# Cross-attention with an image prompt: another order of the work in an iteration, value rows loaded in pieces, and the last chunk's keys issued by SP

## The chip, the core and the metric

The kernel runs on one core of a Trainium2 chip. Five engines work side by side and wait for each other only through semaphores: PE (matrix products), DVE and POOL (element-wise work and reductions), ACT (exponentials and copies) and SP, which here does nothing but issue DMA transfers. ACT issues transfers too, so there are two DMA queues: q1 is SP's and q10 is ACT's. The metric is the device time of one execution in microseconds (us), lower is better. The median of three runs of the kernel before is 553.94 us (551.46 to 557.03). The execution that was profiled took 551.7 us, and its trace spans 549.9 us.

## The reference

16 batch items, each with 256 queries of 320 channels, 77 text tokens and 43 image tokens of 512 channels, and 20 heads of 16 channels:

```python
q = x @ Wq;  k = text @ Wk;  v = text @ Wv;  ki = ip @ Wk_ip;  vi = ip @ Wv_ip
text_out   = softmax(q_h k_h^T * scale) v_h                     # per head, 77 text tokens
text_probs = softmax(q k^T * scale)                             # all heads together
sem        = ((text_probs @ text) @ ip^T) * scale               # 256 x 43, the same for all heads
ip_probs   = softmax(q_h ki_h^T * scale + 0.5 * sem) * spatial_mask
out        = (text_out + ip_probs vi_h) @ Wout + bout + x
```

## The kernel before

Batch items go in 8 pairs. Keys, values and some products of tokens are made at the start and in iteration 0. Then iteration i (0 to 9) works on four pairs at once, a step of the chain for each: pair i+1 gets its queries, its text softmax and its semantic term (called `nxt` in the code), pair i its first pass of scores, which only finds the maxima (`cur`), pair i-1 its second pass, the exponentials and the products with the values (`old`), and pair i-2 its projection and output (`fin`). Each iteration has ten steps s = 0 to 9, and every engine's function `iteration` writes down by hand what it does in which step. So the order of each engine's instructions is fixed in the program, and an engine that waits holds up all that is written behind.

The names that matter here:

- `rows(i, r)` on PE (L446) is one of ten units of the first pass: eight products of queries and keys and two of the semantic term into the PSUM tiles SQ, about 0.6 us of PE. `row_max` on DVE (L836) reduces each unit to maxima (two instructions, L847). There is one SQ buffer, so `rows(r)` waits until DVE has reduced unit r-1 (`need(pe, sq_max, UNITS * p + r)`, L454). Units 0 to 3 use the first eight heads (chunk 0), 4 to 7 the next eight (chunk 1), 8 and 9 the last four (chunk 2).
- `columns(i-1, s)` on PE (L476) makes the logits of two heads in the tiles ST, ACT takes their exponential (L707) into the buffers `pt`, and `value_products` (L494) multiplies those with ones (NZ) and with the values (NU). `reciprocals` on ACT and `normalise` on DVE follow for every second step.
- Queries and keys of the passes lie in `qpack` and `kpack`, which are filled by transfers inside the SBUF: six slots per chunk, a transfer of 16 partitions each (two per slot in chunk 2). SP issues `pack_keys` and `pack_queries` for chunks 0 and 1 of pair i+1 and the queries of chunk 2 of pair i. The twelve key transfers of chunk 2 (`pack_last_keys`, L611) are issued by ACT, two in each of the steps 1 to 6 of iteration i, and `rows(i, 8)`, which is in step 7, waits for all twelve.
- ACT also issues, in step 2, `load_queries` (x of pair i+2) and `load_values` (L646): the values of pair i from DRAM, 77 text rows and 43 image rows of 2,560 bytes for each of the two items, four transfers in all, between the key transfers.
- SP moves the normalised heads into another partition layout (`regroup`, L260), POOL adds mask and sum (`hidden`), and `project` on PE (L520) makes the output of pair i-2 in two halves. SP loads x of pair i-2 once more (L294, `xr`), POOL adds the bias to it (`residual`, four instructions, L955), DVE adds the projection (`output`, L866), and SP writes it out (L309).
- At the iteration's end PE transposes the maxima (`maxima_T`, L467), ACT copies them (`maxima_out`) and SP sends them to four partitions of `qpack` (`maxima_rows`, L256); `columns` of the next iteration wait for that.

Of the kernel before, what the change touches and what calls it, by code (L numbers as in the profile page):

```python
# [48 lines left out]


ROWS_BEFORE = {0: 0, 1: 1, 2: 3, 3: 4, 4: 5, 5: 6, 6: 7, 7: 8, 8: 9}
ROWS_AFTER = {1: 2}


L_AT, T_AT, S_AT, PROJECT_AT = 2, 4, 5, (7, 8)
# [18 lines left out]
def xattn_kernel(nc, xT, xr, ctxt, ctxi, fside, wq, wk, wkip, wv, wout, bout, cf, cb, krows, out):  # L74
    ctx = ExitStack()
    with ctx:
# [36 lines left out]
        pt = [[space[0:TOK, Q2 * (2 * i + u):Q2 * (2 * i + u + 1)] for u in range(2)] for i in range(2)]  # L113
        at = 4 * Q2
# [6 lines left out]
        hs = space[:, at:at + 5 * S].rearrange("p (b q) -> p b q", b=5)  # L121
        at += 5 * S
# [12 lines left out]
        v_sb = [[sb(f"v_sb{i}{u}", [TOK, 2 * C], F32) for u in range(2)] for i in range(2)]  # L135
# [85 lines left out]
        def _(sp):  # L221
# [16 lines left out]
            def pack_queries(p, c):  # L238
                need(sp, q_low, 3 * p + c + 1)
                for s in range(SLOTS):  # L240
# [37 lines left out]
            def iteration(i):  # L278
                cur, old, fin, nxt = kinds(i)
                if fin:  # L280
                    regroup(i - 2, 1)
                if cur:
                    need(sp, st_mm, 20 * (i - 1))
                    pack_queries(i, 2)
                    semantic_row(i)
                if fin:
                    regroup(i - 2, 2)
                if i == 2:
                    sp.wait_ge(v_mm, V_ALL)
                    for slot in range(4):  # L290
                        sp.wait_ge(d_vw[slot], 16 * (5 if slot < 2 else 3))
# [24 lines left out]
        def _(pe):  # L316
            def queries(p):

                need(pe, d_xT, 16 * p)
                need(pe, mT_done, p - 1)  # L320
# [88 lines left out]
            def text_logits(p):  # L409

                need(pe, q_rs, 3 * p + 3)
                need(pe, q_low, 3 * p + 3)
                need(pe, k_low, 3 * (p // 2) + 3)
                for c in range(2):
                    for u in range(2):
                        at = TOK2 * p + TOK * u + TEXT[u][0]
                        for t in range(2):
                            cols = slice(S * u + P * t, S * u + P * (t + 1))
                            for a, b in zip(Q_PART, K_PART):
                                pe.matmul(PJ[u][:, T * t:T * (t + 1)], q01[:, c, a, cols], kp01[:, c, b, at:at + T],  # L420
                                          start=(c == 0 and t == 0 and a + b == 0), stop=False, skip_group_check=True)
                for t in range(2):
# [8 lines left out]
            def text_probs_T(p):  # L431
                need(pe, l_normed, p + 1)
                for t in range(TILES):
# [3 lines left out]
            def semantic(p):  # L437
                need(pe, pT_done, p + 1)
                need(pe, l_exped, p + 1)
# [6 lines left out]
            def rows(p, r):  # L446

                u, t0, c = unit(r)
                if r == 0:
                    need(pe, s_pack, p + 1)  # L450
                if r in (0, 4, 8):
# [15 lines left out]
            def maxima_T(p, fin, nxt):  # L467
                need(pe, m_split, p + 1)
                need(pe, o_done, TILES * (p - 2) + 3 if fin else 0)
                need(pe, pT_done, p + 2 if nxt else 0)  # L470
                for t in range(TILES):
                    mm = pe.transpose(PJ[0].bitcast(BF16)[0:4 * H, P * t:P * (t + 1)],
# [21 lines left out]
            def value_products(p, s):  # L494

                m, b = divmod(s, 2)
                at = slice(S * b, S * (b + 1))
                need(pe, exped, 20 * p + 2 * s + 2)
                if b == 0:
                    need(pe, ln_done, 5 * p + m)  # L500
                for u in range(2):
                    for j in range(2):
                        g = 2 * u + j
                        mm = pe.matmul(NZ[32 * g:32 * (g + 1), at], ones[u], pt[s % 2][u][:, S * j:S * (j + 1)],  # L504
                                       start=(b == 0), stop=True, skip_group_check=True)
                mm.then_inc(z_mm, 1)
                if s == 0:
                    need(pe, d_v[p % 2], 64 * (p // 2 + 1))
                if b == 0:
                    need(pe, nu_done, 5 * p + m)  # L510
                for u in range(2):
                    for j in range(2):
                        g, h = 2 * u + j, 2 * s + j
                        mm = pe.matmul(NU[32 * g:32 * (g + 1), at],  # L514
                                       v_sb[p % 2][u][:, 2 * D * h:2 * D * (h + 1)],
                                       pt[s % 2][u][:, S * j:S * (j + 1)],
                                       start=(b == 0), stop=True, skip_group_check=True)
                mm.then_inc(pv_mm, 1)

            def project(p, t, nxt):  # L520

                if t == 0:
                    need(pe, hs_done, 3 * p + 3)
                    need(pe, d_wout, 16)
                    need(pe, pT_done, min(p + 4, PAIRS))
                    need(pe, s_rest, min(p + 4, PAIRS))
                    need(pe, mT_done, min(p + 2, PAIRS))
                    need(pe, o_done, TILES * p)
                else:
                    need(pe, o_done, TILES * p + 2)  # L530
                for kb in range(5):
                    for u in range(2):
                        half = slice(64 * u, 64 * (u + 1))
                        mm = pe.matmul(PJ[u][:, 0:C], hs[half, kb, P * t:P * (t + 1)], wout_sb[half, kb, :],  # L534
# [13 lines left out]
            for item in START:  # L548
# [5 lines left out]
                elif item == "T":  # L554
                    pe.wait_ge(d_cf, 32)
                    text_probs_T(0)
                elif item == "S":
                    semantic(0)
# [3 lines left out]
            def iteration(i):  # L562
                cur, old, fin, nxt = kinds(i)
                for s in range(STEPS):
                    if s == 0:
                        if nxt:
                            queries(i + 1)
                        if fin:
                            value_products(i - 2, 8)
                            value_products(i - 2, 9)  # L570
                    if cur and s == 9:
# [514 lines left out]
```

## Time and profile before

| | |
|---|---|
| median of 3 runs | 553.94 us (551.46 to 557.03) |
| profiled execution, its span | 551.7 us, 549.9 us |
| PE busy | 436.1 us, 79% of the span |
| weight loads (PEld), beside PE | 274.2 us |
| ACT, DVE, POOL busy | 206.7, 190.1, 125.1 us |
| TensorE clock granted, mean | 0.916 of full speed |
| DMA engines' time: SP's queue q1, ACT's queue q10 | 39.5%, 13.2% |

Busy shares are averages over stages that have different limits, and PE's busy time grows when its clock is low, so 79% says neither that PE is the limit nor that it isn't. What is worth more is one iteration in the middle of the run, in order of time, with the waits in brackets and the clock beside it.

### The profile page before, as it was taken

What the parts mean: (1) busy time and instruction counts of PE and PEld (TensorE: products, weight loads), DVE (VectorE), ACT (ScalarE), POOL (GpSimd) and SP (SyncE); (2) the same over time, 40 slices, a digit from 0 to 9 for tenths busy, and PEclk for the clock granted to TensorE, in tenths of its full rate; (3) what the DMA queues carried; (4) which work ended last, traced back from release to release, by engine and by line L of the source; (5) the groups of instructions that cost most, each with busy time, mean ns of one, the idle gap of its engine ahead of it and who ended that gap; (6) DMA issues with size and microseconds to landing.
All of it is one profiled execution on the core that took longest, in us unless ns stands there. A gap on an engine that the chain in (4) does not pass through costs nothing.

```text
span 549.9 us, 10712 instructions
## 1 busy us (share of the span) xinstructions
PE 436.1 (79%) x4320; PEld 274.2 (50%) x4320; DVE 190.1 (35%) x324; ACT 206.7 (38%) x429; POOL 125.1 (23%) x129
## 2 busy tenths in 40 slices
PE   5799999993969883988298839984799587787955
PEld 2797787651644542555154526452546354453423
DVE  0122522202444442455144424443435344341111
ACT  2333323213444452255134622543154414435630
POOL 0313320001003510243022401250035003304242
PEclk9999999996988986999699977998699969899998
DMA  8989593342368581638254645376254744314131
GB/s 306 313 162 150 86 156 145 110 153 68 100 108 118 150 162 42 162 114 176 60 102 152 181 80 85 123 200 103 61 143 131 124 77 132 121 49 160 40 131 70
DMA packets 64740, 70.18 MB, mean 128 GB/s; under 512 B 26634, under 2 KB 52906, under 8 KB 64554
## 3 DMA queue, kind: packets, MB, share of 16 engines
q1 hardware_dynamic: 48740, 47.61, 39.5%
q10 hardware_dynamic: 15952, 21.90, 13.2%
q8 instruction: 34, 0.56, 0.5%
q14 instruction: 14, 0.11, 0.1%
HBM read 24.91 MB, written 10.16 MB: 64 GB/s over the span
## 4 chain that ended last, share of the span: by engine, by line
PE 57%; DMA 11%; DVE 11%; ACT 9%; ACTq 6%; issue 4%; POOL 1%; DVEq 0%; SPq 0%
PE PJ L534 10%; DMA kpack<-kp 10%; DVE m_neg L847 6%; PE SQ L459 6%; PE ST L486 5%; PE PJ L328 5%; PE ST L490 3%; PE NZ L504 3%; PE NU L405 3%; PE NZ L405 3%; PE NU L514 3%; ACT space L716 3%; ACT space L714 3%; DVE space L863 3%; PE ST L362 2%
## 5 line engine op out<-in xcount | busy, mean ns | idle before, releaser
L707 ACT ACTIVATE space<-ST 120x512 f32<-120x512 f32 x160 | 86.4, 592 | 137.8 <-PE ST L490 137.7
L847 DVE TENSOR_REDUCE m_neg<-SQ 128x8 f32<-128x616 f32 (+1 forms) x160 | 97.5, 651 | 97.5 <-PE SQ L463 97.5
L459 PE MATMUL SQ<-kpack,qpack 96*128 96x120 bf16 x640 | 57.8, 226 | 75.2 <-DMA kpack<-kp 51.0
L459 PEld LDWEIGHTS SQ<-kpack,qpack 96*128 96x128 bf16 x640 | 44.6, 102 | 103.5 <-DMA kpack<-kp 54.4
L534 PE MATMUL PJ<-wout_sb,space 64*128 64x320 f32 x320 | 57.2, 509 | 7.0 <-POOL space L950 6.0
L863 DVE TENSOR_TENSOR space<-NU,space 128x512 f32<-128x512 f32 x40 | 27.7, 692 | 92.1 <-ACT space L716 92.1
L514 PE MATMUL NU<-space,v_sb 120*32 120x256 f32 x640 | 50.5, 388 | 9.5 <-DVE space L863 9.5
L486 PE MATMUL ST<-qpack,kpack 101*120 101x256 bf16 x320 | 53.9, 293 | 2.7 <-issue 1.8
L504 PE MATMUL NZ<-space,cfs 120*32 120x256 f32 x640 | 52.2, 398 | 3.7 <-ACT space L714 3.6
L939 POOL TENSOR_TENSOR sem_low<-sem_rest,sem_mid 128x512 bf16<-128x512 f32 x8 | 9.2, 1155 | 183.8 <-ACT sem_mid L696 183.8
L534 PEld LDWEIGHTS PJ<-wout_sb,space 64*128 64x128 f32 x320 | 35.3, 224 | 26.0 <-issue 10.8
L947 POOL TENSOR_TENSOR space<-space,mask_sb 128x512 f32<-128x512 f32 (+1 forms) x24 | 26.6, 1110 | 89.3 <-PE PJ L534 68.8
L934 POOL TENSOR_TENSOR q<-q_rest,q 128x512 bf16<-128x512 f32 (+1 forms) x24 | 23.6, 994 | 101.4 <-ACT q L671 101.4
L486 PEld LDWEIGHTS ST<-qpack,kpack 101*120 101x120 bf16 x320 | 37.4, 144 | 8.0 <-ACT space L707 4.1
L463 PE MATMUL SQ<-cbs,sempack 128*128 128x172 bf16 x160 | 40.8, 255 | 0.0
L806 DVE SCALAR_TENSOR_TENSOR q_rest<-PJ,q 128x512 f32<-128x512 f32 (+1 forms) x24 | 13.8, 600 | 68.0 <-ACT q L666 66.1
L328 PE MATMUL PJ<-xT_sb,wq_sb 128*128 128x512 f32 x64 | 31.5, 634 | 4.1 <-DMA wq_sb<-wq 4.1
L714 ACT ACTIVATE space<-NZ 128x512 f32<-128x512 f32 x40 | 23.7, 593 | 28.3 <-issue 12.2
L490 PE MATMUL ST<-sempack,cbs 128*56 128x512 bf16 (+1 forms) x160 | 34.1, 424 | 0.0
L514 PEld LDWEIGHTS NU<-space,v_sb 120*32 120x32 f32 x640 | 19.4, 111 | 29.2 <-DVE space L863 17.5
L666 ACT ACTIVATE q<-PJ 128x512 bf16<-128x512 f32 (+1 forms) x24 | 11.8, 523 | 40.9 <-PE PJ L333 26.1
L955 POOL TENSOR_TENSOR space<-space,bias_sb 128x320 f32<-128x320 f32 x32 | 26.6, 862 | 2.6 <-DMA space<-xr 2.6
(63 smaller groups left out, 489.8 us busy)
## 6 DMA issues: line engine op xcount, KB each, us to landing
qpack<-q SPq DMA_DIRECT2D x96, 128.0 KB, 4.8
space<-space SPq DMA_DIRECT2D x32, 256.0 KB, 4.6
kpack<-kp SPq DMA_DIRECT2D x96, 60.0 KB, 2.7
xT_sb<-xT ACTq DMA_DIRECT2D x7, 768.0 KB, 4.9
space<-xr SPq DMA_DIRECT2D x8, 640.0 KB, 4.2
out<-space SPq DMA_DIRECT2D x8, 640.0 KB, 4.4
v_sb<-vt_d ACTq DMA_DIRECT2D x16, 192.5 KB
qpack<-q SPq DMA_DIRECT2D x96, 32.0 KB, 2.6
```

The lines of the kernel that those rows point to most:

```text
L328: pe.matmul(PJ[c], wq_sb[:, k, P * c:P * (c + 1)], xT_sb[:, k, :], start=(k == 0), stop=False)
L459: pe.matmul(SQ[j][:, LH * i:LH * i + TOK], qpack[p % 2][0:R_QK, h0 + i, cols], kpack[p % 2][0:R_QK, h0 + i, TOK * u:TOK * (u + 1)], start= ...
L463: mm = pe.matmul(ip, sempack[p % 3][:, cols], sel_q.rearrange("p (h n) -> p h n", n=N), start=False, stop=True, skip_group_check=True)
L486: pe.matmul(ST[u][0:TOK, S * j:S * (j + 1)], kpack[p % 2][:, h, TOK * u:TOK * (u + 1)], qpack[p % 2][:, h, S * u:S * (u + 1)], start=(j == ...
L490: pe.matmul(ST[u][there, :].rearrange("p (h q) -> p h q", h=2), sel, sempack[p % 3][:, S * u:S * (u + 1)].unsqueeze(1).broadcast_to((P, 2, ...
L504: mm = pe.matmul(NZ[32 * g:32 * (g + 1), at], ones[u], pt[s % 2][u][:, S * j:S * (j + 1)], start=(b == 0), stop=True, skip_group_check=True)
L514: mm = pe.matmul(NU[32 * g:32 * (g + 1), at], v_sb[p % 2][u][:, 2 * D * h:2 * D * (h + 1)], pt[s % 2][u][:, S * j:S * (j + 1)], start=(b = ...
L534: mm = pe.matmul(PJ[u][:, 0:C], hs[half, kb, P * t:P * (t + 1)], wout_sb[half, kb, :], start=(kb == 0), stop=(kb == 4))
L707: act.activation(pt[s % 2][u], ST[u][0:TOK, :], ACT.Exp).then_inc(exped, 1)
L714: act.activation(rec[n % 2], NZ[:, :], ACT.Ln).then_inc(ln_done, 1)
L847: done = dve.tensor_reduce(there, b[:, :, :, t0:t1], AX_X, ALU.max, negate=True)
L863: dve.tensor_tensor(nums[cc % 2][:, Q2 * (m % 2):Q2 * (m % 2 + 1)], NU[:, :], rec[n % 2], ALU.mult).then_inc(nu_done, 1)
```

## The change

It writes the iteration of every engine in another order and moves transfers between the queues. In words:

- SP issues the twelve key transfers of chunk 2, behind the queries of chunk 2 and the semantic row of the same pair. ACT issues none of them any more.
- `load_values` takes the 43 image rows of the two items in pieces: 48 rows for the first item (5 more than needed; `v_sb` gets 128 partitions), 32 and 11 rows for the second. The text rows stay whole. It is five transfers where there were four.
- On PE a step now begins with the other work (queries, text logits, projection, text transposes, the semantic product, or value products), then come `rows(i, s)` and `columns(i-1, s)`. Each step has one unit of rows, so unit 8 is in step 8, not in step 7. `value_products` does two steps' heads at once, in steps 3, 5, 7, 9 and at the start of the next iteration; `pt` has four buffers. The projection's halves are in step 4 and behind step 9, where they were in steps 7 and 8. The maxima are transposed last, into SQ.
- DVE adds the first half of the output in step 4, ahead of `row_max(i, 4)`. The regrouping of a pair's second chunk is issued at the end of an iteration, not at the start of the next; `hs` has two buffers.

```diff
@@ SP @@
+            def pack_last_keys(p, slots):
+                need(sp, st_mm, 20 * (p - 1))
+                need(sp, k_low, 3 * (p // 2) + 3)
+                for s in slots:
+                    for e in range(2):
+                        sp.dma_start(kpack[p % 2][D * s:D * (s + 1), 16:20, TOK * e:TOK * (e + 1)],
+                                      kp2[64 * e:64 * (e + 1), K_PART[s], TOK * p:TOK * (p + 1)]).then_inc(d_kp[2], 16)
             def iteration(i):
                 cur, old, fin, nxt = kinds(i)
-                if fin:
-                    regroup(i - 2, 1)
                 if cur:
                     need(sp, st_mm, 20 * (i - 1))
-                    pack_queries(i, 2)
-                    semantic_row(i)
+                    pack_queries(i, 2, range(0, 3))
                 if fin:
                     regroup(i - 2, 2)
+                if cur:
+                    pack_queries(i, 2, range(3, SLOTS))
+                    semantic_row(i)
+                    pack_last_keys(i, range(SLOTS))
...
+                if old:
+                    regroup(i - 1, 1)
                 if cur:
                     maxima_rows(i)
@@ ACT: load_values @@
-                for u in range(2):
-                    b = 2 * p + u
-                    act.dma_start(v_sb[p % 2][u][TEXT[u][0]:TEXT[u][1], :], vt_d[T * b:T * (b + 1)]).then_inc(d_v[p % 2], 16)
-                    act.dma_start(v_sb[p % 2][u][IP[u][0]:IP[u][1], :], vi_d[N * b:N * (b + 1)]).then_inc(d_v[p % 2], 16)
+                b, there = 2 * p, v_sb[p % 2]
+                act.dma_start(there[0][0:T, :], vt_d[T * b:T * (b + 1)]).then_inc(d_v[p % 2], 16)
+                act.dma_start(there[1][N:TOK, :], vt_d[T * (b + 1):T * (b + 2)]).then_inc(d_v[p % 2], 16)
+                act.dma_start(there[0][T:T + 48, :], vi_d[N * b:N * b + 48]).then_inc(d_v[p % 2], 16)
+                act.dma_start(there[1][0:32, :], vi_d[N * (b + 1):N * (b + 1) + 32]).then_inc(d_v[p % 2], 16)
+                act.dma_start(there[1][32:N, :], vi_d[N * (b + 1) + 32:N * (b + 2)]).then_inc(d_v[p % 2], 16)
@@ PE: iteration @@
+                if fin:
+                    value_products(i - 2, 4)
+                if nxt:
+                    queries(i + 1)
                 for s in range(STEPS):
+                    if nxt and s == 1:
+                        queries_last(i + 1)
+                    if nxt and s == 2:
+                        text_logits(i + 1)
+                    if fin and s == 4:
+                        project(i - 2, 0)
+                    if nxt and s == 6:
+                        text_probs_T(i + 1, fin)
+                    if nxt and s == 8:
+                        semantic(i + 1, fin)
+                    if old and s in (3, 5, 7, 9):
+                        value_products(i - 1, (s - 3) // 2)
+                    if cur:
+                        rows(i, s)
                     if old:
                         columns(i - 1, s)
...
+                if fin:
+                    project(i - 2, 1)
+                if cur:
+                    maxima_T(i)
@@ DVE: iteration @@
+                    if nxt and s == 4:
+                        text_norm(i + 1)
+                    if old and s in (4, 6, 8):
+                        normalise(i - 1, (s - 4) // 2)
+                    if fin and s == 4:
+                        output(i - 2, 0)
+                    if cur:
+                        row_max(i, s)
@@ POOL: iteration @@
+                    if fin and s == 2:
                         hidden(i - 2, 2)
-                    if fin and s == 6:
                         residual(i - 2)
```

How it moves the instructions, at the two places that count below. First SP, in one of the iterations 2 to 6, from the writing of the previous output on. In the kernel before (the `qpack<-q` transfers are the queries of chunk 2, `space<-space` is `regroup`, `space<-xr` the second load of x, the last row the first keys of the next pair):

```order
L309 DMA out<-space 128x1280
L266 DMA space<-space 128x1x512 x2
L247 DMA qpack<-q 16x4x256 x12
L253 DMA qpack<-sem_low 1x20x512
L266 DMA space<-space 128x1x256 x2
L294 DMA space<-xr 128x1280
L235 DMA kpack<-kp 16x8x240 x6
```

The changed kernel at the same place:

```order
L314 DMA out<-space 128x1280
L249 DMA qpack<-q 16x4x256 x6
L268 DMA space<-space 128x1x256 x2
L249 DMA qpack<-q 16x4x256 x6
L255 DMA qpack<-sem_low 1x20x512
L237 DMA kpack<-kp 16x4x120 x12
L297 DMA space<-xr 128x1280
L228 DMA kpack<-kp 16x8x240 x6
```

The load of x stood behind 17 transfers and now stands behind 27: the first two regroupings went, the twelve keys came.

Second DVE, in the same iterations, from the text maxima (L812 before, L807 now) on. Before, the two halves of the output (L871) stand around unit 9 of the maxima, late in the iteration:

```order
L847 TENSOR_REDUCE m_neg<-SQ 128x2x4 x2
L833 SCALAR_TENSOR_TENSOR sempack<-sem_mid,cfs,sem_rest 128x512
L871 TENSOR_TENSOR space<-PJ,space 128x320 x2
L847 TENSOR_REDUCE m_neg<-SQ 128x2x4 x2
L854 CAST m_parts<-m_neg 128x4x40
```

In the changed kernel the first half of the output (L866) stands between the units 3 and 4:

```order
L807 TENSOR_REDUCE l_max<-PJ 128x4
L842 TENSOR_REDUCE m_neg<-SQ 128x8 x4
L813 RECIPROCAL l_rec<-l_den 128x4
L815 TENSOR_TENSOR l_exp<-l_exp,l_rec 128x308
L858 TENSOR_TENSOR space<-NU,space 128x512
L866 TENSOR_TENSOR space<-PJ,space 128x320 x2
L842 TENSOR_REDUCE m_neg<-SQ 128x8 x4
```

So units 4 to 9 of the maxima are now written behind an instruction that needs the loaded x.

## Rows read from the trace of the kernel before

**Rows 1.** The page's chain that ended last, shares of the span by line.

```profile
PE PJ L534 10%; DMA kpack<-kp 10%; DVE m_neg L847 6%; PE SQ L459 6%; PE ST L486 5%; PE PJ L328 5%; PE ST L490 3%; PE NZ L504 3%; PE NU L405 3%; PE NZ L405 3%; PE NU L514 3%; ACT space L716 3%; ACT space L714 3%; DVE space L863 3%; PE ST L362 2%
```

**Rows 2.** Waits of PE: who for whom, us in total, times, longest.

```profile
PE SQ L459 <- DMA kpack<-kp: 51.0, 7, 10.2
```

**Rows 3.** Timeline of PE, iteration 4: start us, us, instructions, [wait before].

```profile
316.14 1.13 PE L442 MATMUL PJ<-pT_sb,g_all 77*128 77x256 f32 x4
317.10 0.38 PE L459 MATMUL SQ<-kpack,qpack 96*128 96x120 bf16 x4
...
318.55 0.64 PE L504 MATMUL NZ<-space,cfs 120*32 120x256 f32 x8
...
328.92 0.58 PE L459 MATMUL SQ<-kpack,qpack 96*128 96x120 bf16 x4 [9.30 <-DMA kpack<-kp]
...
331.54 4.97 PE L534 MATMUL PJ<-wout_sb,space 64*128 64x320 f32 x20
...
338.89 2.96 PE L534 MATMUL PJ<-wout_sb,space 64*128 64x320 f32 x20
341.78 0.64 PE L504 MATMUL NZ<-space,cfs 120*32 120x256 f32 x8
...
342.78 0.42 PE L472 MATMUL PJ<-cbs,m_parts 128*80 128x128 bf16 x4
```

**Rows 4.** Timeline of ACT, same iteration: first value load, last key transfers.

```profile
304.78 0.40 ACTq L650 DMA_DIRECT2D v_sb<-vt_d  x1
...
319.40 0.62 ACTq L617 DMA_DIRECT2D kpack<-kp  x1
```

**Rows 5.** Windows: us, busy us of each engine, PEclk, DMA share, GB/s.

```profile
325.00:327.00 2.00, 0.00 (x0) 0.00 (x0) 0.00 (x0) 0.00 (x0) 0.00 (x0) 0.50 0.07 23
...
sum 58.00, PE 44.89 PEld 26.52 DVE 22.75 ACT 23.22 POOL 14.30; mean PE 2.64 PEld 1.56 DVE 1.34 ACT 1.37 POOL 0.84
```

**Rows 6.** Timeline of SP, same iteration: its DMA issues.

```profile
289.89 7.61 SPq L247 DMA_DIRECT2D qpack<-q  x12
297.60 0.81 SPq L253 DMA_DIRECT2D qpack<-sem_low  x1
298.52 1.25 SPq L266 DMA_DIRECT2D space<-space  x2
...
307.19 5.01 SPq L235 DMA_DIRECT2D kpack<-kp  x6
...
344.60 0.46 SPq L309 DMA_DIRECT2D out<-space  x1
```

**Rows 7.** Line 294, the second load of x: time from issue to landing.

```profile
DMA to landing us min/median/max: 3.9/4.2/4.9
```

**Rows 8.** Timeline of POOL, same iteration: bias added to x.

```profile
305.31 3.33 POOL L955 TENSOR_TENSOR space<-space,bias_sb 128x320 f32<-128x320 f32 x4
```

**Rows 9.** Timeline of DVE, same iteration: output half, then one unit's maxima.

```profile
336.61 0.89 DVE L871 TENSOR_TENSOR space<-PJ,space 128x320 f32<-128x320 f32 x2 [1.53 <-PE PJ L534]
338.23 1.22 DVE L847 TENSOR_REDUCE m_neg<-SQ 128x8 f32<-128x616 f32 x2 [0.73 <-PE SQ L463]
```

**Rows 10.** Timeline of ACT where iteration 1 begins: one value load's issue.

```profile
123.51 5.63 ACTq L650 DMA_DIRECT2D v_sb<-vt_d  x1
```

**Rows 11.** Timeline of PE: waits in iteration 1, its end, iteration 7's.

```profile
133.19 0.58 PE L459 MATMUL SQ<-kpack,qpack 96*128 96x120 bf16 x4 [9.18 <-DVE m_neg L847]
161.68 0.58 PE L459 MATMUL SQ<-kpack,qpack 96*128 96x120 bf16 x4 [3.81 <-DMA kpack<-kp]
170.62 0.42 PE L472 MATMUL PJ<-cbs,m_parts 128*80 128x128 bf16 x4 [0.94 <-DVE m_parts L856]
...
497.31 0.42 PE L472 MATMUL PJ<-cbs,m_parts 128*80 128x128 bf16 x4
```

**Rows 12.** Timeline of PE in iteration 7: a short wait.

```profile
472.56 0.64 PE L504 MATMUL NZ<-space,cfs 120*32 120x256 f32 x8 [1.71 <-ACT space L714]
```

**Rows 13.** Window behind that wait: busy us of each engine, PEclk, DMA share, GB/s.

```profile
476.00:478.00 2.00, 2.00 (x17) 0.77 (x19) 1.03 (x2) 0.72 (x2) 1.30 (x2) 0.50 0.06 26
```

More of the change, by code:

```diff
@@ L111, in xattn_kernel @@
         k_rest = [space[:, at + KT * i:at + KT * (i + 1)] for i in range(2)]
-        pt = [[space[0:TOK, Q2 * (2 * i + u):Q2 * (2 * i + u + 1)] for u in range(2)] for i in range(2)]
-        at = 4 * Q2
+        pt = [[space[0:TOK, Q2 * (2 * i + u):Q2 * (2 * i + u + 1)] for u in range(2)] for i in range(4)]
+        at = 8 * Q2
         rec = [space[:, at + Q2 * i:at + Q2 * (i + 1)] for i in range(2)]
@@ L120, in xattn_kernel @@
         at += 4 * Q2
-        hs = space[:, at:at + 5 * S].rearrange("p (b q) -> p b q", b=5)
-        at += 5 * S
+        hs = [space[:, at + 5 * S * i:at + 5 * S * (i + 1)].rearrange("p (b q) -> p b q", b=5) for i in range(2)]
+        at += 10 * S
         xr_sb = space[:, at:at + TILES * C].rearrange("p (t n) -> p t n", t=TILES)
@@ L134, in xattn_kernel @@
         kpack = [sb(f"kpack{i}", [R_ALL, H, TOK2], BF16) for i in range(2)]
-        v_sb = [[sb(f"v_sb{i}{u}", [TOK, 2 * C], F32) for u in range(2)] for i in range(2)]
+        v_sb = [[sb(f"v_sb{i}{u}", [P, 2 * C], F32) for u in range(2)] for i in range(2)]
         sempack = [sb(f"sempack{i}", [P, Q2], BF16) for i in range(3)]
@@ new lines, in value_products @@
+            def value_products(p, m):
+                n = 5 * p + m
+                need(pe, exped, 20 * p + 4 * m + 4)
+                need(pe, ln_done, n)
+                for b in range(2):
+                    for u in range(2):
+                        for j in range(2):
+                            g = 2 * u + j
+                            mm = pe.matmul(NZ[32 * g:32 * (g + 1), S * b:S * (b + 1)], ones[u],
+                                           pt[(2 * m + b) % 4][u][:, S * j:S * (j + 1)],
+                                           start=(b == 0), stop=True, skip_group_check=True)
+                mm.then_inc(z_mm, 1)
+                if m == 0:
+                    need(pe, d_v[p % 2], 80 * (p // 2 + 1))
+                need(pe, nu_done, n)
+                for b in range(2):
+                    for u in range(2):
+                        for j in range(2):
+                            g, h = 2 * u + j, 4 * m + 2 * b + j
+                            mm = pe.matmul(NU[32 * g:32 * (g + 1), S * b:S * (b + 1)],
+                                           v_sb[p % 2][u][0:TOK, 2 * D * h:2 * D * (h + 1)],
+                                           pt[(2 * m + b) % 4][u][:, S * j:S * (j + 1)],
+                                           start=(b == 0), stop=True, skip_group_check=True)
@@ L555, in _ @@
                     pe.wait_ge(d_cf, 32)
-                    text_probs_T(0)
+                    text_probs_T(0, False)
                 elif item == "S":
-                    semantic(0)
+                    semantic(0, False)
                 else:
@@ L609, in load_tokens @@
                 act.dma_start(ctx_i[:, :, ip], ctxi[:, :, ip]).then_inc(d_ctx[g], 16)
-            def pack_last_keys(p, slots):
-                need(act, st_mm, 20 * (p - 1))
-                need(act, k_low, 3 * (p // 2) + 3)
-                for s in slots:
-                    for e in range(2):
-                        act.dma_start(kpack[p % 2][D * s:D * (s + 1), 16:20, TOK * e:TOK * (e + 1)],
-                                      kp2[64 * e:64 * (e + 1), K_PART[s], TOK * p:TOK * (p + 1)]).then_inc(d_kp[2], 16)
             def keys(n):
@@ L780, in iteration @@
                             filler(item)
[L781 to L784 removed]
+                if cur:
+                    maxima_out(i)
                 if i == 0:
@@ L911, in iteration @@
                                 keys(int(item[1:]))
-                    if nxt and s == T_AT:
-                        text_norm(i + 1)
-                    if nxt and s == S_AT + 1:
-                        sem_parts(i + 1)
-                    if nxt and s == S_AT + 2:
-                        sem_packed(i + 1)
-                    if cur and s == 8:
-                        split_maxima(i)
+                if cur:
+                    split_maxima(i)
+                if old:
+                    normalise(i - 1, 3)
+                if fin:
+                    output(i - 2, 1)
+                if nxt:
+                    sem_packed(i + 1)
             for i in range(PAIRS + 2):
```

177 lines of the change are left out of this document (59 added, 118 removed).

## The prediction

> **What bounds the kernel now.** I read the chain that ended last first: no line has more than a tenth of it, but the one piece that is no computation, the transfer of keys into `kpack`, has 10% [rows 1]. The list of waits says who waits: PE, in `rows`, seven times, 51.0 us in all, up to 10.2 us [rows 2]. Then I took one iteration in order of time. In iteration 4 PE ends step 6, stands for 9.30 us before unit 8, and then runs on [rows 3]. ACT issued the last two key transfers at 319.40, the end of a series that has the value loads from 304.78 on in its midst [rows 4]. Such keys come late: unit 8 starts at 328.92. The windows tell why. While PE stands, the DMA engines are almost idle: a share of 0.07 of 16 is 1.1 engines, and they move 23 GB/s [rows 5]. One engine is at work and fifteen are not. The two loads of 43 image rows are 110 KB each, 220 KB; at 23 GB/s one engine needs 9.6 us for them, and the keys stand behind them in ACT's queue. That is a reading of mine; no row names the transfer.
>
> The wait costs twice. The clock falls to 0.50, which is 1.2 GHz, while PE stands [rows 5], and stays there for a while: the first half of the projection takes 4.97 us, the second 2.96 us [rows 3]. With unit 8 and its columns (331.54 - 328.92 = 2.62 us against 1.45 us for unit 7 and its columns) this is 2.0 + 1.2 = 3.2 us an iteration. So of 57.5 us some 12.5 go with the keys. PE's own work is the 44.89 us it was busy in this iteration [rows 5] less 3.2, 41.7 us; it is the next limit.
>
> **Keys to SP, values in pieces.** Both remove the wait: the keys no longer stand behind the value loads in a queue, and the loads are cut. The keys are issued within 20 us of the iteration's start (below), and unit 8 comes some 35 us in, so they have over 10 us to land. What the pieces themselves take no row shows. Bounds: a transfer of 640 KB over 128 partitions lands in 3.9 to 4.9 us [rows 7], one engine would take the 9.6 us as now. I take the lower, since the values are needed only in the next iteration and either end then costs nothing; the upper one is a rival.
>
> The Trainium skill, page "DMA: Bandwidth & Descriptors", section "Why a DMA increments its semaphore by 16 and not by 1", has it that a transfer runs on the largest number of engines, up to 16, that divides its outermost sizes: 43 rows on one, 48 and 32 on sixteen, 11 on eleven. The one busy engine agrees for 43; no run here shows the pieces. By it the sum stays as it is.
>
> **What is late next: x for the output.** SP's order puts all twelve keys ahead of the load of x, and DVE's order puts the first half of the output, which needs x, ahead of the maxima of unit 4. PE can't start unit 5 without those. Let T be the start of the maxima's transposes, the last thing PE does in an iteration (342.78 in iteration 4 [rows 3]). SP has issued the old output by 344.60 + 0.46 = T + 2.3 [rows 6]; the new place of the projection's second half, right before T, doesn't make that later, as DVE's half output takes 0.89 us [rows 9]. From there: twelve query transfers 7.61, regrouping 1.25, semantic row 0.81 [rows 6], twelve keys at the same 0.63 each, 7.6, and 0.1 between kinds, 0.4 in all: x is issued at T + 20.0. It lands 4.2 us later [rows 7], T + 24.2. POOL has to add the bias to three of its four tiles before DVE may finish the half, 3 x 0.83 = 2.5 [rows 8]: T + 26.7. One tile of the output, 0.45, and the maxima of unit 4, 1.22 [rows 9]: **unit 5 starts at T + 28.4**.
>
> Behind it PE has until the next T: five units with their columns, 5 x 1.45 (317.10 to 318.55), the text transposes (as those of the maxima, 0.4), the semantic product 0.96 (316.14 to 317.10), value products of four steps at 1.00 (341.78 to 342.78), and a half projection 2.89 (338.89 to 341.78) [rows 3]: 15.5 us. So this circle of SP, POOL, DVE and PE closes in 28.4 + 15.5 = **43.9 us**. PE alone would be at unit 5 at T + 41.7 - 15.5 = T + 26.2 and so waits some 2 us there. The other new waits lie under this: the projection needs the text logits out of PSUM, which ACT reads behind six loads; at some 0.4 us an issue [rows 4] that costs about 1 us ahead of unit 5. The maxima row is issued by T + 1.8, and `columns` want it only after the value products, the queries and one unit, some 7 us later.
>
> The Trainium skill, same page, section "Issuing engines are not separate DMA queues", speaks against the move: SP's and ACT's transfers run on the same 16 engines, and another issuer only saves issue time. By it the move lifts 7.6 us from ACT, which has slack (23.22 of 58 us busy [rows 5]), and lays them on SP ahead of x. With the keys left on ACT, x would be there 7.6 us earlier and PE would be the limit, 41.7 instead of 43.9 us. No run yet shows that.
>
> Two additions. SP's issues stretch when loads are in flight: six took 5.01 us at 307.19 [rows 6], against 3.8. In the new order ACT's x and values fall into SP's keys; between 0 and 1.2 us, I take 0.6. And a wait of 1.71 us was followed by a window at clock 0.50 [rows 12, 13]; 2 to 3.5 us at half speed lose 1.0 to 1.7 us. With a wait of some 2 us I take that as an even chance, 0.7. **Forecast for iterations 2 to 6: 45.2 us** each. In iteration 7 there is no next pair: PE comes to unit 5 some 10 us earlier and waits longer for the same T + 28.4; left are 15.5 - 1.4 = 14.1 us, and a low clock as now, 3.2: 45.8 us.
>
> **The sum.** Before, T goes from 170.62 (iteration 1) to 497.31 (iteration 7) [rows 11]: 326.7 us in six periods. Now 5 x 45.2 + 45.8 = 271.8: 54.9 us less. In iteration 1, ACT stood 5.63 us in issuing one value load [rows 10] and PE 9.18 us behind it; with pieces I take 0.4 us for that load [rows 4] and 0.8 for two more, 4.4 less. Its wait for keys, 3.81 [rows 11], goes, and half of two stretches at low clock, 3.2. Together 11.4; 14.6 if both stretches go, 8.2 if neither does. Iteration 0 and the end behind 497.31 keep their work; I count nothing there. 551.7 - 54.9 - 11.4 = 485.4 for an execution like the profiled one; the median of the runs is 2.2 above that one, so **487.5 us**.
>
> **Rivals.**
> - **PE is the limit** (0.10). x arrives in time because SP issues faster than I count, and the clock stays up. For it: PE's extra wait is only some 2 us. Against it: the 27 issues before x would have to be an eighth shorter than those shown. 5 x 41.7 and about 32 for iteration 7 make 240.5, with 14.6 off iteration 1: 551.7 - 86.2 - 14.6 + 2.2 = 453.
> - **SP's issues stretch** (0.17). SP now issues 58 transfers an iteration, of the same bytes in less time. At the 0.83 us of the stretched row [rows 6] the 27 before x cost 5 us more, the period is 49 to 50 and PE's low clock certain: 510 us.
> - **The keys, or x, stay late** (0.07): the change doesn't do what it says. The pieces still run on one engine and hold up every transfer that uses it. For it: one busy engine in the windows. x at T + 33.6 instead of T + 24.2 makes periods of 53 to 55: about 540 us; within this, no change to be measured, 0.02.
> - **Slower than before: SP becomes the bound** (0.04). All 58 issues are in one line. From 0.95 us each, SP's line with its two waits for PE is over 57 us; at 1.0 us periods of 60 give 551.7 + 5 x 60 + 50 - 326.7 - 11.4 + 2.2 = 566. Against it: only groups near loads in flight come to 0.83, the rest lie at 0.63.
>
> **Numbers.** The forecast has 0.62: its own range, both additions at nothing or at full (periods of 43.9 or 46.8), and iteration 1 with 14.6 or 8.2 off, is 475 to 500. The range of 468 to 508 holds it, the ground towards the first rival's 453 and most of the second rival; the rest is some 2 in 10. Faster by over 1% (about what a measurement of this kernel can tell from no change) are all but the last cases, 0.94; within 1%, 0.02; slower, 0.04.
>
> **What would show it.** Right: no wait of `rows` for keys; unit 5 waiting 2 to 5 us for DVE, DVE waiting in `output` for POOL, POOL in `residual` for x; x issued some 20 us behind T; periods of 44 to 47 us, and iteration 7 with a wait of 10 us or more. Wrong: a wait for keys above 1 us, unit 5 without a wait, SP's groups of six above 4.5 us, or `columns` waiting for the maxima's row.

## The result

| | median, us | runs | against before, measured together |
|---|---|---|---|
| before | 553.37 | 551.46 to 557.03 | |
| changed | 514.51 | 508.87 to 516.48 | 0.927 [0.918, 0.936] |

The kernel before has one execution more here than ahead of the prediction, so its median is 553.37 us. The change saves 39 us. The forecast was 487 us with a range of 468 to 508: the sign was right, the gain was to be 66 us. The profiled execution took 516.48 us with a span of 514.7 us, so the two spans differ by 35.2 us.

PE's list of waits in the changed kernel (same columns as [rows 2]) no longer has keys in it. Two waits lead it:

```profile
PE SQ L467 <- DVE m_neg L842: 28.6, 8, 6.0
PE PJ L542 <- issue: 11.0, 5, 3.4
```

The first is unit 5 waiting for the maxima of unit 4, once in each of iterations 2 to 7 (27.3 of the 28.6 us). The second is the first half of the projection. In the iteration below it starts at 282.28, right behind ACT's text exponentials, and the first of those had waited 2.5 us behind ACT's six loads. Behind the wait of unit 5 stand DVE, which waits for POOL, and POOL, which waits for x:

```profile
POOL space L951 <- DMA space<-xr: 89.0, 8, 16.6
DVE space L866 <- POOL space L951: 46.3, 12, 7.7
```

One iteration in order shows the circle. T is again the start of the maxima's transposes, here 261.65 and, one period later, 312.13. First SP's queue behind T (start us, us, instructions), which answers to [rows 6]:

```profile
263.51 0.45 SPq L314 DMA_DIRECT2D out<-space  x1
264.07 4.44 SPq L249 DMA_DIRECT2D qpack<-q  x6
268.61 1.23 SPq L268 DMA_DIRECT2D space<-space  x2
269.88 3.79 SPq L249 DMA_DIRECT2D qpack<-q  x6
273.77 0.80 SPq L255 DMA_DIRECT2D qpack<-sem_low  x1
274.67 7.80 SPq L237 DMA_DIRECT2D kpack<-kp  x12
282.51 0.59 SPq L297 DMA_DIRECT2D space<-xr  x1
```

The old output goes out at T + 1.9, and x at T + 20.9. POOL gets x 7.4 us later; then DVE (in brackets the idle time before and what ended it):

```profile
289.94 3.31 POOL L951 TENSOR_TENSOR space<-space,bias_sb 128x320 f32<-128x320 f32 x4 [14.30 <-DMA space<-xr]
```
```profile
290.84 0.49 DVE L866 TENSOR_TENSOR space<-PJ,space 128x320 f32<-128x320 f32 x1 [6.89 <-POOL space L951]
292.47 0.49 DVE L866 TENSOR_TENSOR space<-PJ,space 128x320 f32<-128x320 f32 x1 [1.14 <-POOL space L951]
292.88 1.21 DVE L842 TENSOR_REDUCE m_neg<-SQ 128x8 f32<-128x616 f32 x2
```

PE in the same stretch, which answers to [rows 3]:

```profile
261.65 0.42 PE L478 MATMUL SQ<-cbs,m_parts 128*80 128x128 bf16 x4
...
282.28 4.65 PE L542 MATMUL PJ<-wout_sb,space 64*128 64x320 f32 x20 [1.90 <-issue]
294.15 0.58 PE L467 MATMUL SQ<-kpack,qpack 96*128 96x120 bf16 x4 [3.90 <-DVE m_neg L842]
...
309.24 2.96 PE L542 MATMUL PJ<-wout_sb,space 64*128 64x320 f32 x20
312.13 0.42 PE L478 MATMUL SQ<-cbs,m_parts 128*80 128x128 bf16 x4
```

Unit 5 starts at 294.15, T + 32.5, and PE needs 18.0 us from there to the next T. Twice in the period PE runs at the lower clock: the first half projection takes 4.65 us where the second takes 2.96, and the first matrix products of unit 5 take 0.58 us where they take 0.38 at full clock [rows 3].

### The profile page after: what moved, and what is told of

The parts are those of the page before. It is cut to its first block, busy times and chain, and to the rows that moved or that the text cites. A ratio compares the mean times of both kernels' runs of the same rounds, so it can differ in the third digit from the quotient of the medians.

```text
span 514.7 us, 10693 instructions
## 1 busy us (share of the span) xinstructions
PE 436.6 (85%) x4320; PEld 287.4 (56%) x4320; DVE 184.1 (36%) x324; ACT 207.1 (40%) x429; POOL 125.1 (24%) x129
## 4 chain that ended last, share of the span: by engine, by line
PE 58%; issue 16%; POOL 7%; SPq 5%; DVE 5%; DMA 4%; ACT 3%; ACTq 2%; DVEq 0%; POOLq 0%
PE SQ L467 6%; PE PJ L332 6%; PE NZ L509 5%; PE PJ L542 5%; PE ST L492 5%; PE NU L520 5%; PE ST L496 3%; PE NU L409 3%; PE NZ L409 3%; POOL space L951 3%; PE ST L366 3%; DVE m_neg L842 2%; POOL q L930 2%; DMA space<-xr 2%; PE SQ L471 2%
## 5 line engine op out<-in xcount | busy, mean ns | idle before, releaser
L467 PE MATMUL SQ<-kpack,qpack 96*128 96x120 bf16 x640 | 59.7, 231 | 28.7 <-DVE m_neg L842 28.6
L467 PEld LDWEIGHTS SQ<-kpack,qpack 96*128 96x128 bf16 x640 | 46.2, 105 | 57.6 <-DVE m_neg L842 34.2
L542 PE MATMUL PJ<-wout_sb,space 64*128 64x320 f32 x320 | 53.7, 484 | 17.6 <-issue 11.0
L492 PE MATMUL ST<-qpack,kpack 101*120 101x256 bf16 x320 | 56.3, 303 | 11.8 <-issue 8.7
L542 PEld LDWEIGHTS PJ<-wout_sb,space 64*128 64x128 f32 x320 | 35.1, 209 | 32.5 <-issue 17.8
L492 PEld LDWEIGHTS ST<-qpack,kpack 101*120 101x120 bf16 x320 | 39.2, 149 | 17.7 <-issue 12.2
L509 PE MATMUL NZ<-space,cfs 120*32 120x256 f32 x640 | 45.4, 404 | 0.0
L520 PE MATMUL NU<-space,v_sb 120*32 120x256 f32 x640 | 44.3, 396 | 0.0
L866 DVE TENSOR_TENSOR space<-PJ,space 128x320 f32<-128x320 f32 x32 | 14.8, 488 | 71.8 <-POOL space L951 46.3
L332 PE MATMUL PJ<-xT_sb,wq_sb 128*128 128x512 f32 x64 | 32.7, 658 | 4.2 <-DMA wq_sb<-wq 4.2
L520 PEld LDWEIGHTS NU<-space,v_sb 120*32 120x32 f32 x640 | 21.6, 115 | 15.4 <-issue 2.7
```

Of the source, the lines that this page charges most:

```text
L332: pe.matmul(PJ[c], wq_sb[:, k, P * c:P * (c + 1)], xT_sb[:, k, :], start=(k == 0), stop=False)
L467: pe.matmul(SQ[j][:, LH * i:LH * i + TOK], qpack[p % 2][0:R_QK, h0 + i, cols], kpack[p % 2][0:R_QK, h0 + i, TOK * u:TOK * (u + 1)], start= ...
L492: pe.matmul(ST[u][0:TOK, S * j:S * (j + 1)], kpack[p % 2][:, h, TOK * u:TOK * (u + 1)], qpack[p % 2][:, h, S * u:S * (u + 1)], start=(j == ...
L509: mm = pe.matmul(NZ[32 * g:32 * (g + 1), S * b:S * (b + 1)], ones[u], pt[(2 * m + b) % 4][u][:, S * j:S * (j + 1)], start=(b == 0), stop=T ...
L520: mm = pe.matmul(NU[32 * g:32 * (g + 1), S * b:S * (b + 1)], v_sb[p % 2][u][0:TOK, 2 * D * h:2 * D * (h + 1)], pt[(2 * m + b) % 4][u][:, S ...
L542: mm = pe.matmul(PJ[u][:, 0:C], hs[p % 2][half, kb, P * t:P * (t + 1)], wout_sb[half, kb, :], start=(kb == 0), stop=(kb == 4))
```

## The experiments

Each was timed beside the kernel before. T is always the start of the maxima's transposes.

| | median, us | ratio to before |
|---|---|---|
| x ahead of SP's keys | 476.61 | 0.857 [0.850, 0.863] |
| kernel before, keys on SP alone | 508.86 | 0.916 [0.912, 0.921] |
| kernel before, pieces alone | 522.66 | 0.939 [0.932, 0.946] |
| changed, whole loads of 43 rows | 543.75 | 0.979 [0.974, 0.984] |
| changed, ACT's loads in step 5 | 509.59 | 0.919 [0.915, 0.923] |
| x ahead of the keys, loads in step 5 | 480.88 | 0.863 [0.854, 0.872] |
| changed, keys back on ACT | 485.73 | 0.875 [0.869, 0.881] |
| changed, DVE's half output later | 484.64 | 0.871 [0.864, 0.878] |
| x ahead of the keys, loads in step 3 | 465.75 | 0.841 [0.834, 0.848] |
| changed, x behind six more | 534.70 | 0.966 [0.959, 0.973] |

**x ahead of the keys.** In SP's `iteration` of the changed kernel:

```diff
                     semantic_row(i)
+                if fin:
+                    need(sp, d_out, 16 * (i - 2))
+                    sp.dma_start(xr_sb[:], xr[i - 2]).then_inc(d_xr, 16)
+                if cur:
                     pack_last_keys(i, range(SLOTS))
-                if fin:
-                    need(sp, d_out, 16 * (i - 2))
-                    sp.dma_start(xr_sb[:], xr[i - 2]).then_inc(d_xr, 16)
```

> The changed kernel, but SP issues the load of x for the output ahead of the twelve keys. Theory 'circle' (the period of iterations 2 to 7 is closed by x, POOL's bias, DVE's half output, the maxima of unit 4 and unit 5 on PE): x is issued at about T + 14, lands by T + 20, and unit 5 no longer waits for it. The period falls from 50.1 us (300.8 us for six) to 43 to 45, PE's own work and the wait ahead of the projection: 470 to 485 us. Rival 'PE and its clock' (the low clock and the waits of PE's own chain set the period, x only fills them): no more than 10 us off, 505 or above.

476.6 us: one transfer moved ahead of twelve others is worth 38 us. In the iteration with T = 292.29 x is issued at 306.33, T + 14.0. Its line's landing times are close to those of before [rows 7]:

```profile
DMA to landing us min/median/max: 3.8/4.2/4.5
```

The same line of the changed kernel:

```profile
DMA to landing us min/median/max: 4.0/5.2/9.3
```

**Keys on SP alone, in the kernel before.**

The added line is in SP's `iteration`, the removed ones in ACT's; `pack_last_keys` itself is the function of the change.

```diff
                     semantic_row(i)
+                    pack_last_keys(i, range(SLOTS))
...
-                    if cur and 1 <= s <= SLOTS:
-                        pack_last_keys(i, [s - 1])
```

> The kernel before with one part of the change alone: the twelve keys issued by SP behind its query rows and the semantic row; value loads still of 43 rows, layout as before. Theory 'queue' (keys came late because they stood behind the value loads in ACT's queue): SP issues them before the value loads start, so the seven waits of 51.0 us go, and most of the low clock behind them: 480 to 492 us, which would be better than the whole change. Rival 'engine' (the busy DMA engine is shared by both queues, so the keys stay late on any queue): a wait of 5 us or more in each iteration, 520 to 540 us.

508.9 us. The wait for keys is gone, as the theory of the queue said, but the time lies between the two expectations. The first of these waits took its place (1.8 us in the kernel before); the second was there before (24.1 us):

```profile
PE ST L496 <- issue: 21.5, 7, 4.8
PE SQ L469 <- DVE m_neg L846: 18.8, 22, 6.3
```

`columns` at the start of an iteration wait for the maxima's row. In one iteration SP issues it at 314.07, the last step of its semaphore in the trace is at 322.84, and `columns` start at 322.93. In each of the seven waits `columns` start 0.1 us behind that last step. The row takes 8.8 us here, where it took 4.0 us in the kernel before (issued at 343.86, landed at 347.90).

**Pieces alone, in the kernel before.**

```diff
-                    act.dma_start(v_sb[p % 2][u][IP[u][0]:IP[u][1], :], vi_d[N * b:N * (b + 1)]).then_inc(d_v[p % 2], 16)
...
+                act.dma_start(there[0][T:T + 48, :], vi_d[N * b:N * b + 48]).then_inc(d_v[p % 2], 16)
+                act.dma_start(there[1][0:32, :], vi_d[N * (b + 1):N * (b + 1) + 32]).then_inc(d_v[p % 2], 16)
+                act.dma_start(there[1][32:N, :], vi_d[N * (b + 1) + 32:N * (b + 2)]).then_inc(d_v[p % 2], 16)
```

> The kernel before with the other part alone: the image rows of the values in pieces of 48, 32 and 11, everything else as before, keys still on ACT. Theory 'one engine' (the two loads of 43 rows run on one DMA engine and hold the keys up): keys land some 2.5 us after their last issue, PE waits 2 to 3.5 us instead of 9, the clock falls less often, and the 5.6 us issue at the start of iteration 1 shrinks: 490 to 510 us. Rival (some other transfer was the slow one, or the pieces also run on one engine): 545 to 556 us.

522.7 us, outside the 490 to 510. The waits for keys shrink as expected, from 51.0 to 19.0 us, but do not vanish; the many short waits for DVE, which were 24.1 us before, are now as long in total:

```profile
PE SQ L459 <- DVE m_neg L850: 19.7, 21, 5.0
PE SQ L459 <- DMA kpack<-kp: 19.0, 7, 4.0
```

**Whole loads in the changed kernel.** The reverse edit.

> The changed kernel with the value loads whole again (43 rows). Theory 'one engine shared': x for the output is in flight beside those loads and has a sixteenth of its bytes on the busy engine, so it lands later by 4 to 8 us in each of iterations 2 to 7, and iteration 1 gets its 5 us issue back: 540 to 565 us. Rival (queues don't hold each other up): only iteration 1 loses, 515 to 522 us.

543.8 us. Unit 5 now waits up to 14 us although keys and x are in SP's queue and the loads in ACT's. The second line is x's time from issue to landing, the third a window at the end of one of these waits, to be read as in [rows 5] (us, busy us by engine, PEclk, DMA share, GB/s):

```profile
PE SQ L467 <- DVE m_neg L839: 59.9, 7, 14.0
```
```profile
DMA to landing us min/median/max: 3.9/9.2/13.0
```
```profile
300.00:302.00 2.00, 0.00 (x0) 0.00 (x0) 1.30 (x3) 0.00 (x0) 1.48 (x2) 0.50 0.06 21
```

In this iteration x was issued at 285.07 and landed at 298.1, so the window lies behind x's landing: one engine in sixteen (a share of 0.06) is still at work, 20 us after the loads were issued. The Trainium skill, page "DMA: Bandwidth & Descriptors", section "Why a DMA increments its semaphore by 16 and not by 1", gives a load of 43 rows one engine; this window agrees. What x met is in its semaphore, which rises in 16 steps: in iterations 3 to 6 the fifteenth step comes 4.9 to 6.8 us behind the issue, the last 11.9 to 13.0 us. In the changed kernel the last comes after 4.9 to 7.4 us in the same iterations. So a load of 43 rows on one queue holds up one part of a transfer on the other. That this part is the one on the busy engine is the reading that fits; the trace does not name the engine of a part. One thing that both theories expected did not come: iteration 1 has no issue of 5 us again, and its T is at 157.44, against 159.23 in the changed kernel.

**ACT's loads later.**

```diff
-                    if i + 2 < PAIRS and s == 2:
+                    if i + 2 < PAIRS and s == 5:
                         load_queries(i + 2)
-                    if cur and i >= 2 and s == 2:
+                    if cur and i >= 2 and s == 5:
                         load_values(i)
```

> The changed kernel, but ACT issues its load of x for the next pair and the five value loads in step 5 instead of step 2 (both are needed only in the next iteration). Theory 'loads of ACT in the way': in the changed kernel x for the output took 5 to 9 us to land because ACT's 1.4 MB went out just ahead of it, and the first half of the projection waited 1.5 to 3.4 us for text exponentials that stood behind those issues. Then x lands in 4 to 4.5 us, unit 5 starts at T + 28 to 29, the projection no longer waits, periods are 45 to 47 us: 488 to 500 us. Rival 'SP's own line': x is late because of the 27 transfers that SP itself puts ahead of it; its landing stays at 5 to 9 us and the time at 508 to 517 us.

509.6 us: my theory here fell, the rival is nearer. The projection no longer waits, yet PE only comes to unit 5 sooner and waits there longer:

```profile
PE SQ L467 <- DVE m_neg L842: 38.4, 8, 6.9
PE ST L492 <- issue: 12.5, 7, 5.2
```

x is still issued 22.3 us behind T (means of iterations 2 to 6) and lands 5.3 us later, against 6.6 in the changed kernel. So of the 2.4 us that x's landing was above my 4.2, ACT's loads account for some 1.3. Most of that is iteration 2, 9.3 us in the changed kernel and 4.8 here; over iterations 3 to 6 the means are 5.9 and 5.4.

**x ahead of the keys, and the loads in step 5.** Both edits.

> The changed kernel with x for the output issued ahead of SP's twelve keys (476.6 us by itself) and ACT's loads in step 5. Theory: what was left then in every iteration was ACT's six issues ahead of the text exponentials, 1.6 to 2.7 us of waiting and a half projection at 4.65 instead of 2.96 us, so some 3 us in five periods and a little elsewhere: 458 to 468 us, the projection not waiting, PE near its own 42 us an iteration. Rival: the loads only move their harm to a later step (softmax exponentials behind six issues, columns waiting): 470 to 480 us.

480.9 us, not below the 476.6 of x ahead of the keys alone (the intervals of the ratios overlap): the rival. The projection's wait is gone, and `columns` wait instead, 21.7 us against 9.6 with x ahead of the keys alone:

```profile
PE ST L493 <- issue: 21.7, 7, 5.1
```

**Keys back on ACT, with layout and pieces.** `pack_last_keys` as in the kernel before.

> The changed kernel (new layout, pieces) with the twelve keys of the last chunk issued by ACT again, two in each of the steps 1 to 6. Theory 'SP's line': SP has 12 issues less ahead of x, x goes out some 8 us sooner, unit 5 no longer waits, and the keys, with no transfer of 43 rows ahead of them, land in time: 470 to 485 us. Rival 'another queue costs as much': ACT's issues hold up its exponentials and the keys come late again behind x and the values, as in the kernel before with pieces alone (19 us of waiting for keys): 495 to 520 us.

485.7 us, at the upper edge of the theory's 470 to 485 and far from the rival's. x is issued 13.4 us behind T (mean of iterations 2 to 6), where it was 22.0. In the new order with the pieces in place, the third part of the change costs 514.5 - 485.7 = 29 us.

**DVE's half output later.**

```diff
-                    if fin and s == 4:
+                    if fin and s == 6:
                         output(i - 2, 0)
                     if cur:
                         row_max(i, s)
```

> The changed kernel, but DVE adds the first half of the output ahead of the maxima of unit 6 instead of those of unit 4; no transfer and no other engine moves. Theory 'circle over DVE's order': unit 5 waits only because DVE stands in that half; now the same wait meets PE two units later, at the text transposes and units 6 and 7, so 2 to 3 us of slack are won an iteration: 495 to 506 us, no wait of unit 5. Rival: the order on DVE doesn't matter, PE is held by the projection and the low clock: 510 to 518 us.

484.6 us, a larger gain than the 495 to 506 expected. No transfer was moved, so x comes no sooner (landing 3.9/5.0/9.0 us, min/median/max). The link over DVE's order is shown; what remains is a shorter wait at the text transposes, five times, 1.6 us at most:

```profile
PE PJ L440 <- DVE space L866: 8.2, 5, 1.6
```

**x ahead of the keys, loads in step 3.** As above with `s == 3`, which is behind the text exponentials.

> x for the output ahead of SP's twelve keys, and ACT's loads in step 3, just behind the text exponentials, instead of step 2 (476.6 us) or step 5 (480.9 us). Theory: in step 2 they cost the projection 1.6 to 2.7 us of waiting, in step 5 they are still in flight when the maxima's row goes out, and the columns of the next iteration wait 2 to 5 us for it; step 3 has little of both: 464 to 472 us. Rival: wherever they stand, something waits for them as long: 475 to 481 us.

465.8 us, as expected, and the fastest version: 16% below the kernel before. One whole period, T = 285.76 to 326.92, nearly fills PE at full clock:

```profile
286.00:327.00 41.00, 40.09 (x469) 24.82 (x467) 22.96 (x39) 22.66 (x48) 13.77 (x15) 1.00 0.80 170
```

**x behind six more transfers.** SP's `pack_keys(i + 1, 0)` goes ahead of the load of x.

> The changed kernel with x for the output moved the other way: behind six more transfers of SP, the keys of the next pair's first chunk, in the iterations that have a next pair. Theory of the circle (x, POOL, DVE, unit 5): six issues of 0.65 to 0.75 us put x 4 to 4.5 us later, and every one of five periods grows by that: 532 to 540 us, unit 5 waiting 7 to 10 us. Rival: the wait of unit 5 is only slack that PE would spend elsewhere (projection, columns), and the time grows by less than half of that: 515 to 525 us.

534.7 us, as expected. x goes out 4.2 us later behind T (26.3 against 22.0, means of iterations 2 to 6), and these five periods grow by 4.1 us each (272.5 against 251.8 us for the five). Unit 5 waits:

```profile
PE SQ L468 <- DVE m_neg L843: 48.9, 8, 10.8
```

## Why the prediction was wrong

**Right: the mechanism.** The keys' wait is gone, unit 5 waits in their place, and behind it stand DVE, POOL and x. Moving x either way moves the time (476.6, 514.5, 534.7 us), and opening the circle at DVE without touching x gives 484.6 us. The link from x landed to unit 5 was to take 4.2 us (T + 24.2 to T + 28.4). It measured 4.20 to 4.22 us in each of the six iterations. Not all signs came true: in iteration 7 `columns` waited 4.5 us for the maxima's row, which I had named as a sign of being wrong, and unit 5 waited 6.0 us there, not 10 or more.

**Iteration 1: the number was right, by chance to the tenth, and its cause only in part.** It was to end 11.4 us earlier. T went from 170.62 [rows 11] to

```profile
159.23 0.42 PE L478 MATMUL SQ<-cbs,m_parts 128*80 128x128 bf16 x4 [2.31 <-DVE m_parts L851]
```

which is 11.4 us. PE's first queries of iteration 1 start 0.8 us later than before (118.6 against 117.8), and from there to T it is 12.2 us shorter. ACT's value issues take 3.4 us less, where I had 4.4; the waits of 9.18 and 3.81 us [rows 11] are gone, and others of 3.36 and 2.31 us came where the sum left 4.8 us of the first. I had put part of this down to the pieces. But with whole loads in the changed kernel T comes at 157.44, no later, and the eight value issues take 7.2 us there, none over 1.41: the issue of 5.63 us went without the pieces. Why it went is open. The end behind iteration 7 was counted at no change and grew by 2.1 us (52.6 to 54.7).

**Wrong: the length of the circle.** The six periods from iteration 1's T to iteration 7's,

```profile
460.03 0.42 PE L478 MATMUL SQ<-cbs,m_parts 128*80 128x128 bf16 x4
```

take 300.8 us, forecast 271.8. Iterations 2 to 6 take 50.4 us each, forecast 45.2; iteration 7 takes 49.0, forecast 45.8. Three terms of the sum were too small (means of iterations 2 to 6; landed is where POOL starts on x):

| term | forecast, us | measured, us | short by |
|---|---|---|---|
| T to the issue of x | 20.0 + 0.6 | 22.0 | 1.4 |
| x from issue to landing | 4.2 | 6.6 | 2.4 |
| landed to unit 5 | 4.2 | 4.2 | 0 |
| unit 5 to the next T | 15.5 + 0.7 | 17.5 | 1.3 |

- *"It lands 4.2 us later."* This is the step that failed most. I took the landing from a place where x goes out with little beside it and used it for a place behind twelve keys and beside up to 1.4 MB of ACT's loads. In the kernel before, x goes out 5 us ahead of the value loads [rows 4], and the window 299 to 304 holds x's transfer (issued at 299.82) and moves 200 GB/s x 5 us = 1.0 MB, of which x is 0.66. In the changed one the window 282 to 290 holds it and moves 1.7 MB:

```profile
299.00:304.00 5.00, 4.61 (x88) 3.44 (x85) 2.78 (x5) 1.68 (x4) 3.32 (x4) 1.00 0.69 200
```
```profile
282.00:290.00 8.00, 7.72 (x68) 5.28 (x68) 1.35 (x3) 3.68 (x8) 0.06 (x1) 0.79 0.86 211
```

  With x ahead of the keys the landing is 4.2 us again (median). In the changed kernel the steps of x's semaphore show a part that comes late: over iterations 2 to 6 the fifteenth of the 16 comes 5.1 us behind the issue and the last 6.5; in iteration 2 they come at 4.65 and 9.26. With ACT's loads in step 5 the means are 4.9 and 5.2. So what those loads cost is nearly all in the last part. Which of them held it up is not shown. I knew both sets of loads: the 0.6 us that I set down for ACT's went to SP's issues alone, and nothing to the landing.
- *The issue of x.* The groups of the listing above are 4.44 and 7.80 us where I had 3.8 and 7.6; over iterations 2 to 6 the twelve keys take 7.6 to 9.4 us, and the old output goes out up to 1.1 us later than T + 2.3. The rival "SP's issues stretch" named this at 0.83 us an issue and 510 us; its time was nearly right, its cause is only 1.4 of the 5.2 us.
- *The low clock.* I took a loss of 0.7 us, an even chance of 1.0 to 1.7. It came in every iteration: with x ahead of the keys PE goes from unit 5 to the next T in 337.09 - 321.64 = 15.45 us, my 15.5, at full clock. In the changed kernel the same work takes 16.8 to 18.0 us, 1.4 to 2.6 more. So PE ran 2.8 to 5.2 us of it at half speed, where I had 2 to 3.5 us without a row that shows them. The wait before it is about twice what I thought, 2.9 to 5.4 us instead of some 2 us, because of the first two terms. That a shorter wait would have kept the clock up is not shown: the shortest, 2.94 us, was followed by the largest loss, 2.6, and the longest, 5.38, by the smallest, 1.4.

**The keys left on ACT.** The prediction gave the sum with the keys left on ACT as 41.7 us a period instead of 43.9 us, some 13 us in all. The run with the keys on ACT gains 29 us over the change, and x goes out 8.6 us sooner there, the issue time of the twelve keys, where the prediction had 7.6. The Trainium skill, page "DMA: Bandwidth & Descriptors", section "Issuing engines are not separate DMA queues", has it that another issuer saves only issue time, and calls that time usually small relative to the transfer. Here one issue took 0.65 us and the landing of such a key transfer 2.4 us (median), but twelve issues in a row took 7.80 us, more than the 4.2 us in which x landed when it went ahead of them.

**Where the gain lies.** In the old order pieces alone are worth 32 us and keys on SP alone 46 us, against the 554.6 us measured beside them: each by itself shortens PE's wait for keys, from 51.0 us to 19.0 and to none. In the new order the pieces are worth 29 us (543.8 to 514.5). The new order is worth 37 us with the pieces alone (522.7 to 485.7) and costs 35 us with the keys on SP alone (508.9 to 543.8); without either it was not run. The keys on SP cost 29 us there, because the output stands in step 4 in front of the maxima and x behind the keys. In the old order the projection's first half comes behind unit 8 [rows 3], and with the same twelve transfers ahead of x DVE waited for POOL only 1.9 us in all, although x took 13.1 us to land (median); DVE's half output waited for PE:

```profile
DVE space L870 <- PE PJ L544: 31.0, 13, 9.6
```

**PE as the limit.** The rival's 41.7 us a period was a good measure of PE in iterations 2 to 6: the fastest version has periods of 45.7, 41.9, 40.6, 41.2 and 43.4 us there. Its iteration 7 takes 39.2 us, where that rival had about 32.

What stays open: how much of the remaining 1.1 us of x's landing is due to the keys themselves and how much to SP's queries ahead of them, which was not tried by itself, and which transfers kept the engine of x's last part busy.

## What to carry to other kernels

When transfers move within a queue, follow the largest one that now stands behind them to whoever waits for it, and close the circle back to the queue. Take its landing time from a row with the same traffic beside it; a landing read in a stretch with less traffic is likely to be too short. If a wait of some microseconds on PE remains in the forecast, count the low clock behind it in full: here it cost 1.4 to 2.6 us behind each wait of unit 5 in iterations 2 to 6.

## What the runs showed of the hardware

- The same transfer of 640 KB landed in 3.8 to 4.5 us ahead of twelve small transfers of 15 KB each, and, in iterations 2 to 6, in 4.9 to 9.3 us behind them with loads from the other queue in flight.
- A load of 43 rows on ACT's queue delayed one of the sixteen parts of a 640 KB load on SP's: fifteen landed within 4.9 to 6.8 us, the last after 11.9 to 13.0 us (changed kernel with whole loads, iterations 3 to 6; with the pieces, 4.9 to 7.4 us).
- A wait's length alone does not tell whether the clock falls. With x ahead of the keys, the projection waited 1.57 us in one iteration and then ran at 1.2 GHz (4.65 us), and 2.71 us in another and ran at full clock (2.96 us):

```profile
182.12 2.96 PE L543 MATMUL PJ<-wout_sb,space 64*128 64x320 f32 x20 [2.71 <-issue]
...
268.93 4.65 PE L543 MATMUL PJ<-wout_sb,space 64*128 64x320 f32 x20 [1.57 <-issue]
```

- ACT's ten value issues at the start of iteration 1 took 6.0 us in pieces (121.09 to 127.07), none over 0.71 us. Before, eight took 9.4 us, one of them alone 5.63 [rows 10]; in the changed kernel with whole loads eight took 7.2 us, none over 1.41.
